# Another place for the ten h tiles in the selection stage of a graph-and-experts kernel, and the extra items' shares read from PSUM

### Which function is being tuned?

```
h     = (x @ W.T).reshape(n, 8, 64)
e     = leaky_relu(e_src[src] + e_dst[dst], 0.2) * (1 + et_emb[type]) * weight
e     = exp(e - e_max[dst]);  alpha = e / (e_sum[dst] + 1e-10)
out   = zeros.at[dst].add(h[src] * alpha) + x          # then a layer norm with gamma, beta
```

### What does the change do?

The table H_AT puts tile t behind group 2t+1 (the second group of piece t) where it stood behind group 3t+2. So the ten tiles now lie in pieces 0 to 9, and the last six pieces hold none. HELD follows: tile t is stored behind the key load of piece t+3.

The second edit copies the shares of the nine extra items into PSUM, into the place of the first columns' totals, which were used by the first items long before; the extra items then read their shares there, as the other 79 do. ACT goes on reading them in SBUF.

```diff
-        H_AT = {3 * t + 2: t for t in range(NT)}
+        H_AT = {2 * t + 1: t for t in range(NT)}
...
                 if i == NG:
                     v.wait_ge(s("px_in"), 16 * NX)
+                    link(v.tensor_copy(totals[:, 0:2, 0:NX, :], p_c[:, NM:NCX, :].rearrange("p (w u) h -> p u w h", u=2)))
...
                 else:
-                    w = p_c[:, 2 * i:2 * i + 2, 0:HV]
+                    w = totals[:, 0:2, i - NG, 0:HV]
```

### What did one profiled run look like?

The page is one execution under the profiler, slowest core; times in us unless marked ns, Lnnn a source line. Parts: engine busy times, 40 slices in busy tenths (PEclk is TensorE's granted clock), DMA queues, the critical chain, the costliest instruction groups (busy, mean ns, idle before and its releaser), DMA issues.

```text
span 818.5 us, 9486 instructions
## 1 busy us (share of the span) xinstructions
PE 644.0 (79%) x3122; PEld 306.1 (37%) x3122; DVE 497.9 (61%) x935; ACT 233.6 (29%) x555; POOL 279.2 (34%) x290
## 2 busy tenths in 40 slices
PE   2849999327999987693349999999999989898740
PEld 1627666213333332231148455333333333232210
DVE  2958898787999997687894774233333332232206
ACT  1353564315554444353157111100101110010100
POOL 1000000687777777778250021222132322222110
PEclk9978999657999999898655999999999999999975
DMA  8304655558789877973522006998999999999318
GB/s 242 105 1 133 165 146 136 143 156 261 210 301 333 272 208 209 324 244 113 196 87 78 0 22 231 366 346 316 405 408 411 412 411 403 412 394 372 135 56 321
DMA packets 69137, 194.02 MB, mean 237 GB/s; under 512 B 15495, under 2 KB 16625, under 8 KB 69090
## 3 DMA queue, kind: packets, MB, share of 16 engines
q1 hardware_dynamic: 37172, 99.80, 34.2%
q0 software_dynamic: 19440, 56.41, 21.6%
q10 hardware_dynamic: 12478, 37.23, 11.8%
HBM read 184.04 MB, written 16.58 MB: 245 GB/s over the span
## 4 chain that ended last, share of the span: by engine, by line
PE 50%; DVE 16%; DMA 14%; POOL 7%; issue 7%; ACTq 1%; DVEq 1%; ACT 1%; SPq 1%; POOLq 0%
PE ps L918 12%; PE ps L1023 12%; PE ps L1036 5%; DMA arena<-in_L_ffn_W_dram 5%; PE ps L782 4%; PE ps L957 3%; POOL ring L512 3%; PE ps L1019 3%; PE ps L873 3%; DMA edge<-in_L_ffn_W_dram 2%; POOL nxb L512 2%; PE ps L854 2%; PE ps L963 2%; DMA ring<-y_rows 2%; POOL xT L512 2%
## 5 line engine op out<-in xcount | busy, mean ns | idle before, releaser
L1579 DVE TENSOR_TENSOR nxb<-ps,nxb 128x256 f32<-128x256 f32 (+1 forms) x33 | 14.0, 425 | 161.3 <-ACT nxb L738 100.3
L512 POOL DMA_INDIRECT nxb<-h_rows,srcx x50 | 48.8, 976 | 158.0 <-DMA h_rows<-ring 143.0
L545 POOL DMA_INDIRECT y_rows<-nxb,slot_tab x32 | 33.4, 1043 | 202.9 <-ACT nxb L741 202.9
L918 PE MATMUL ps<-ring,edge 128*128 128x512 f32 x148 | 70.2, 617 | 25.3 <-DVE ring L1361 16.8
L512 POOL DMA_INDIRECT ring<-h_rows,srcx x74 | 78.0, 1055 | 22.5 <-issue 21.0
L1023 PE MATMUL ps<-arena,nxb 128*64 128x512 f32 x352 | 82.5, 612 | 0.0
L782 PE MATMUL ps<-ident,nxb 128*128 128x128 f32 (+1 forms) x248 | 50.3, 323 | 23.2 <-ACT nxb L685 20.1
L782 PEld LDWEIGHTS ps<-ident,nxb 128*128 128x128 f32 (+1 forms) x248 | 38.8, 206 | 72.0 <-issue 65.6
L1036 PE MATMUL ps<-arena,nxb 128*64 128x512 f32 x260 | 63.9, 604 | 0.9 <-DVE nxb L1582 0.9
L738 ACT ACTIVATE nxb<-ps 128x256 f32<-128x256 f32 (+1 forms) x33 | 12.7, 384 | 179.8 <-PE ps L1023 179.8
L1340 DVE TENSOR_TENSOR xn<-ps,xn 128x512 f32 x88 | 60.2, 684 | 5.4 <-PE ps L918 5.4
(11 more groups left out here) (294 smaller groups left out, 1111.3 us busy)
## 6 DMA issues: line engine op xcount, KB each, us to landing
arena<-in_L_ffn_W_dram SPq DMA_DIRECT2D x47, 1024.0 KB, 11.1
arena<-in_L_ffn_W_dram ACTq DMA_DIRECT2D x29, 1024.0 KB, 10.2
edge<-in_L_ffn_W_dram SPq DMA_DIRECT2D x20, 1024.0 KB, 9.5
arena<-edge_keys SPq DMA_DIRECT2D x22, 320.0 KB
ring<-y_rows SPq DMA_DIRECT2D x9, 512.0 KB, 6.0
ring<-edge_keys SPq DMA_DIRECT2D x10, 320.0 KB
h_rows<-ring SPq DMA_DIRECT2D x10, 256.0 KB, 3.9
nx_rows<-nxb SPq DMA_DIRECT2D x10, 256.0 KB, 2.0
```

Source lines behind the costliest of these rows:

```text
L512: pool.indirect_dma_start(out=slot(k), out_offset=None, in_=h_d[:, :], in_offset=bass.IndirectOffsetOnAxis(ap=srcx[:, k:k + 1], axis=0)).t ...
L545: pool.indirect_dma_start(out=y_d[:, :], out_offset=bass.IndirectOffsetOnAxis(ap=at, axis=0), in_=yo[:, u, :], in_offset=None, bounds_chec ...
L918: o = pe.matmul(ps[:, BANKS[i % len(BANKS)], :], S[:, k % (2 * SB), :], slot(k), start=(u == 0), stop=(u == 1))
```

### How fast was the old version?

| | us |
|---|---|
| three timed runs, median (lowest, highest) | 818.49 (817.14, 819.81) |
| the profiled execution | 820.31 |
| its span, first to last instruction | 818.5 |
| busy: PE, DVE, POOL, ACT | 644.0, 497.9, 279.2, 233.6 |

### What was expected?

PE and DVE bound the selection, POOL's gathers the items, one chain the rest. POOL gains 10.0 - 1.5 + 2.7 (11.2), plus 9.6 of the 12.2 us hole: 20.8 earlier, 797.7 against the median 818.49; range 791 to 808.

### What happened to the run time?

New time over old: 0.9738, so faster.

The changed kernel took 796.4 us (median of 4 runs, 795.74 to 798.13) where the kernel before took 817.82 (4 runs, 817.12 to 819.81): a ratio of 0.9738, 95% interval [0.9713, 0.9762], 21.4 us less. The forecast was 797.7, with a range of 791 to 808. Lines from 1347 on stand one lower in the changed kernel: the multiply is 1362, the operation on rstd 1405, the scale 1411; line 1347 is the new copy. This profiled execution began its first group 0.83 us later than the one before (61.35 against 60.52); its second group was shorter (1.78 against 2.18), so that the first tile starts at 65.58 where the third group stood at 65.17.

A forecast was written before the change was run, and what follows sets the result against it.

The forecast's parts named there:

- DVE's first operation behind it: End of the selection: line 1275 starts near 158, the selection ending 7.7 us later (4.6 to 20.2).
- the first load of the sum: Selection: load of piece 13's keys, which meets the gathers late, taken as 7 us against 6.88 in the profile before.
- The second load: Selection: load of piece 15's keys, taken as 8 us, near the undisturbed row of 6.88.
- DVE's own bound of 155.0: Selection: from 126.6 DVE has four pieces of 4.82, two of 3.90 and a last reduction of about 0.95.
- the upper end, a doubling: Selection: key loads sharing DMA engines with gathers take twice 6.88, so the selection ends at 170.6.
- The rival of starving keys: Selection: gathers fill DMA queues; gain gone at 18 us per key load, 822 us at 20 each; chance 0.04.
- the wait ahead of the 47th: Items: POOL waits some 9 us for item 0's slot, so the 47th gather starts at 202.9, 10.0 us earlier than before.
- The second stop: Items: POOL's 77th gather waits for item 20's slot; 1.5 us allowed.
- the 2.7 of stretched gathers: Items: POOL's gathers after the 47th return to the steady step, 162.1 us in place of 164.8.
- The rival that they wait: End of items: item 86 or 87's multiply is stopped until 379.7 despite shares in PSUM; gain 11.2, 807.3 us; chance 0.09.
- The rival by which DVE slips in: First norm: DVE's operations pass between POOL's ten additions, 3.5 us more gained, 794.2 us; chance 0.16.
- this stage keeps its length of 418: Norm, routing and experts behind line 1404: still 418 us, so the end gains what the first norm gains.

The follow-up runs named there:

- with no gathers: Changed kernel with POOL's first gather held back until PE has ended all 32 groups, so no gather meets a key load: 813.42 us, ratio 0.9961.
- the shares alone: Changed kernel with the h tiles back behind every third group, only the extra items' shares in PSUM: 806.11 us, ratio 0.988 to the kernel before.
- with pauses: Kernel before, with each of POOL's ten additions of beta waiting until the one ahead of it has ended: 806.0 us, ratio 0.9866.
- two kernels with the same selection: Changed kernel with tiles back behind every third group (806.11 us), and kernel before with POOL waiting after each addition of beta (806.0 us).
- the last round: Changed kernel unaltered, and with tiles to the 24th group, eight additions, or both, on one chip: 796.42, 795.07, 797.14, 793.36 us; kernel before 814.09.

### Why was the prediction right?

- **Selection.** The 21st group was forecast at 125.2; it came at 125.85, 125.4 net of the later start. DVE's first operation behind it was forecast at 158.1 and came at 159.31, 158.9 net. Two errors inside cancelled: the first load of the sum took 5.88 and not 7, but the group between the two loads (136.69) took 2.18 in place of 1.25, which no term held. The second load was put at 8 and took 8.17, the one between them, which the sum left out, 7.84. PE's other slow groups cost nothing, since DVE waited for keys alone. DVE's own bound of 155.0 adds up to 154.6 by its terms; with no gathers the selection ended at 155.64.
- **Price of the keys.** The rule of the Trainium skill on taking turns (DMA: Bandwidth & Descriptors, Queues, rings and completion order) was held for the upper end, a doubling. From 5.1 to 5.8 without gathers the loads went to 5.88, 7.84 and 8.17; the last, 5.13 without, took up to 9.16 in the other profiles, a factor of 1.6 to 1.8. So they stayed below a doubling. The rival of starving keys, which needed 18 for each, falls.
- **Gathers.** The start was forecast at 128.7 (129.52), the wait ahead of the 47th at some 9 (9.04), that gather at 202.9 (204.07, or 203.7 net). The second stop was put at 1.5 and was 1.37 with the usual 0.30 in it, 1.1. From the 47th to the last gather 163.32 passed; less 1.1 this is 162.2, where 162.1 was forecast. So the 2.7 of stretched gathers was gained. The last gather was forecast at 366.5 and came at 367.39.
- **The multiplies.** None waits; that the evidence was indirect did no harm here, and only the run decided it. The rival that they wait (807.3) falls by 368.75 and 371.81. The Trainium skill (SBUF — State Buffer, Who interferes with whom) says that a DVE instruction with at most one SBUF input, outside certain fast modes, does not contend with GpSimd; these two rows agree. The operation on rstd has one input in SBUF too and was stopped; that it ran in such a mode no run here shows.
- **The event.** It was forecast at the end of the ten additions, 379.8; it came at 380.70. DVE was there at 377.59, so the operation was shut out over two and a half additions. The rival by which DVE slips in (794.2) falls for a run without pauses. The same section of the Trainium skill says that whichever starts first holds the pair "for the whole instruction"; by that the operation would have passed within one addition, 1.2 us. It took 3.11 here, 3.79 with the shares alone, and 13.17 in the kernel before; with pauses in the run the multiply took 2.29. The measurement decides: in a run without pauses the wait is to the run's end, within 0.04 us wherever the operation on rstd met it.
- **The sum.** 20.8 was forecast at the event; 20.0 was found as read, 20.4 net of the later start. The time fell by 21.4, not by 20.8, and the span of the profiles by 24.6: the 4.6 to 4.7 beyond the event are the two lengths of the last stage, before having the longer one and the changed kernel the shorter. The forecast's condition that this stage keeps its length of 418 held only within 5: the clock in the routing, worth 3.5, was no term of it. The profile of before was also a late one in the selection: its 150.40 was 148.25 and 148.40 in two kernels with the same selection. Against these the delay of the selection is near 10, where 7.7 was forecast, and the gain at the event near 18, which fits the medians of the last round (814.09 to 796.42, 17.7). So the saving is 18 to 21, by which executions of before one compares with. The mechanism came out at each stop that the prediction names. That the total came within 1.3 us is in part luck: the longer delay of the selection on the one side, and the late profile of before and the clock in the routing on the other, offset each other.

### What carries over to other kernels?

When one engine's work is moved ahead to release another sooner, follow the released engine to its next stop: here 18 us of earlier start became 9, since slots came free no sooner, and a start 4.4 us later cost nothing. An instruction of DVE that takes 13 us in place of 1 and ends with a run of POOL's is a wait. An input in PSUM or a pause in POOL's run ends it, and a shorter run shortens it. A gain of less than the spread of the stage behind it has to be read at an event ahead of that stage, and many runs are needed to see it in the time. Where two executions of one kernel differ, compare when each stage starts behind a common event: here that put most of the difference into 14 us of PE's products.

### What was not expected of the hardware?

- **PE's clock at the end of the selection.** Without tiles among the groups PE waits for DVE between them, and from 133.41 on the groups take up to 2.18 in place of 1.25, the time of the lower clock level (1.2 GHz); the granted clock is 0.76 over 125.90 to 159.30, with PE busy 21.98 of 33.40. With no gathers in the same stage only two groups were slow (2.18 and 1.74), and the granted clock was 0.92; but four were in the second profile of the changed kernel (1.55 to 2.18), where gathers ran too. That the gathers bring it about is not shown. Before, with tiles up to the end, it was 1.00 from 115 to 150.40, PE being busy 30.45 of 35.40.
- **POOL's run of additions is one wait for those operations of DVE that it stops,** even for one on 128x2 elements that takes 0.17 by itself (3.11 here).
- **Two lengths of one stage:** 412.5 to 415.1 and 417.9 to 419.6 behind the event, with no value between in 14 profiles (in five of them the additions behind it are placed otherwise). The first 86 or 90 us hold most of the difference: PE's clock rises near 43 us behind the event in the changed kernel and near 51 before.
